# Projection work of the attention passes dealt out differently, with later constants and merged waits

**Profiler page.** How to read it: one execution, slowest core, us unless ns; L and a number is a source line. 1 busy time by engine, 2 the same in 40 slices (tenths; PEclk the granted TensorE clock), 3 DMA queues, 4 the chain that set the end, 5 groups by cost and what they waited for, 6 DMA issues and landing times.

```text
span 1304.8 us, 26451 instructions; the slowest of 8 cores (1295.9 to 1304.8 us)
## 1 busy us (share of the span) xinstructions
PE 1248.8 (96%) x9968; PEld 676.3 (52%) x9968; DVE 446.8 (34%) x807; ACT 706.6 (54%) x792; POOL 182.8 (14%) x258
## 2 busy tenths in 40 slices
PE   4989999999999999999988999999999999999997
PEld 2645756656657566565444544444444444444443
DVE  1444243343443334424242575212221222132123
ACT  0058878888788898888998755111112211301123
POOL 2002112122021111211323010210011011101100
PEclk9999999999999999999998999999999999999999
DMA  9922323323233232223673023850245134504512
GB/s 151 165 38 50 58 51 59 59 58 59 42 66 58 50 66 43 50 47 61 138 178 99 10 74 121 284 158 19 81 148 157 67 108 150 163 31 132 159 49 112
DMA packets 39447, 119.83 MB, mean 92 GB/s; under 512 B 13344, under 2 KB 13344, under 8 KB 37152
## 3 DMA queue, kind: packets, MB, share of 16 engines
q0 software_dynamic: 24672, 100.68, 32.7%
q1 hardware_dynamic: 14656, 17.47, 4.2%
HBM read 145.13 MB, written 27.39 MB: 132 GB/s over the span
## 4 chain that ended last, share of the span: by engine, by line
PE 87%; ACT 5%; DMA 3%; issue 2%; DVE 2%; POOL 0%; DVEq 0%; ACTq 0%; POOLq 0%
PE pp L354 20%; PE ops L678 16%; PE dps L1130 13%; PE gps L1076 13%; PE ups L1070 13%; PE sps L628 9%; ACT pt L636 5%; DMA xb<-xP 3%; PE dps L975 3%; PE pp L312 1%; PE tps L1001 0%; PE pp L273 0%; DVE pt L656 0%; PE pp L291 0%; DVE sq L418 0%
## 5 line engine op out<-in xcount | busy, mean ns | idle before, releaser
L636 ACT ACTIVATE pt<-sps,cbias 128x1024 bf16<-128x1024 f32 x544 | 571.5, 1118 | 92.8 <-PE sps L628 87.0
L678 PE MATMUL ops<-pt,vbuf 64*65 64x512 bf16 (+3 forms) x2560 | 331.0, 346 | 7.3 <-DVE pt L656 4.1
L1082 ACT ACTIVATE sgb<-gps 128x512 bf16<-128x512 f32 x96 | 57.3, 597 | 369.5 <-PE gps L1076 369.5
L628 PE MATMUL sps<-qbuf,kbuf 64*128 64x512 bf16 (+3 forms) x1280 | 220.6, 347 | 12.3 <-ACT pt L636 11.2
L678 PEld LDWEIGHTS ops<-pt,vbuf 64*65 64x65 bf16 x2560 | 153.3, 108 | 91.0 <-issue 26.3
L354 PE MATMUL pp<-xb,wkq 64*128 64x512 bf16 x1344 | 187.5, 379 | 4.1 <-DVE kbuf L370 2.5
L1070 PE MATMUL ups<-x1T,wgu 128*128 128x512 bf16 x768 | 181.4, 379 | 0.0
L1076 PE MATMUL gps<-x1T,wgu 128*128 128x512 bf16 x768 | 181.4, 379 | 0.0
L1130 PE MATMUL dps<-wd,hbuf 128*128 128x512 bf16 x768 | 166.4, 379 | 0.0
L1085 DVE SCALAR_TENSOR_TENSOR hbuf<-ups,sgb 128x512 bf16<-128x512 f32 x96 | 66.4, 692 | 260.7 <-ACT sgb L1082 260.7
L720 POOL TENSOR_TENSOR ofm<-ostg,lb 64x512 bf16<-64x512 f32 x64 | 82.2, 1284 | 365.0 <-DMA lb<-linvd 362.6
(11 more groups left out here) (71 smaller groups left out, 604.9 us busy)
## 6 DMA issues: line engine op xcount, KB each, us to landing
wgu<-wgub POOLq DMA_DIRECT2D x96, 512.0 KB, 3.8
wgub<-wguP POOLq DMA_DIRECT2D x24, 512.0 KB, 5.8
xb<-xP POOLq DMA_DIRECT2D x8, 1024.0 KB, 36.8
lb<-linvd SPq DMA_DIRECT2D x32, 256.0 KB, 3.6
x<-xtok POOLq DMA_DIRECT2D x16, 512.0 KB, 5.8
yout<-x SPq DMA_DIRECT2D x15, 512.0 KB, 2.6
wdb<-wdP POOLq DMA_DIRECT2D x12, 512.0 KB, 5.8
wd<-wdb POOLq DMA_DIRECT2D x6, 1024.0 KB, 6.6
```

What stands on the lines that cost most here:

```text
L628: mm = pe.matmul(buf[:, h * 512 + so:h * 512 + so + w], kt[r, kb * 128:kb * 128 + 128], qt[r, g * 512 + q0:g * 512 + q0 + w], start=True, ...
L636: exp_at[j] = s_act.inc(act.activation(pt[j % NPT][:, :], buf[:, :], AF.Exp, bias=cbias[p % 2][:, 0:1]))
L678: mm = pe.matmul(ops[:, h * 512 + q0:h * 512 + q0 + w], vt[r, c0:c0 + 65], pt[j % NPT][r, h * 512 + so:h * 512 + so + w], start=(s["first" ...
L1082: gps_free[0] = s_act.inc(act.activation(sgb[j][:, :], gps[:, :], AF.Silu, scale=QS))
```

**Old kernel.**

| what | value |
|---|---|
| measured time | 1306.36 us |
| profiled execution, its own time | 1305.8 us |
| its span, slowest core (all cores) | 1304.8 us (1295.9 to 1304.8) |
| TensorE matmul busy | 1248.8 us, 96% |
| ScalarE busy | 706.6 us, 54% |
| VectorE busy | 446.8 us, 34% |
| GpSimd busy | 182.8 us, 14% |
| matmul share of the chain that ended last | 87% |

**Reference program.**

```python
Q, K, V = proj(Wq), proj(Wk), proj(Wv)       # x: 4 x 4096 x 1024, 16 heads of 64
O = softmax(causal(Q K^T / 8)) V
x = layernorm(x + O @ Wo.T)
h = silu(x @ wg.T) * (x @ wu.T)              # int32 weights / 127, hidden 3072
x = layernorm(x + h @ wd.T)
```

**Patch.**

- Of the 48 V groups of passes 2 to 7, the passes 0 to 6 take 7, 7, 8, 7, 7, 8 and 4 (before: 8 in each of 0 to 5, none in 6). A group may now land after its pass has begun: the wait for V is made bank by bank.
- The last pass's K groups 6 and 7 (keys that only its last bank reads) move from pass 6 into pass 7. The bound of pass 7 is made first over the keys 0 to 3071, and once more over all keys for the last bank alone, in the other `cbias` buffer.
- A period takes one filler group and not two halves of different ones (`midway`), and `LIGHT` lists the periods of each pass that take one piece only.
- `firsts` waits once for the newest probabilities of its steps, and not once a step.
- The masks, the identity and `self4` are loaded after the last block of x has landed, and not at the start.
- Four pieces of Wo and the loads of tiles 8 to 15 of x move with the late K groups; the third V weight is loaded ahead of pass 0.

```diff
--- before.py
+++ after.py
@@ -205,9 +205,6 @@
         s_cv = Sem(st, nc, "s_cv")
 
 
-        s_ini.inc(sp_q.dma_start(mk[:, :], maskd), 16)
-        s_ini.inc(sp_q.dma_start(ident[:, :], identd), 16)
-        s_ini.inc(sp_q.dma_start(self4[:, :], selfd), 16)
         dve.memset(onesb[:, :], 1.0)
         dve.memset(onesf[:, :], 1.0)
         dve.memset(epsc[:, :], EPS)
@@ -241,6 +238,11 @@
         load_wq(1)
         load_wv(1)
 
+        wait(sp_q, s_xb[NTS - 1], 16)
+        s_ini.inc(sp_q.dma_start(self4[:, :], selfd), 16)
+        s_ini.inc(sp_q.dma_start(mk[:, :], maskd), 16)
+        s_ini.inc(sp_q.dma_start(ident[:, :], identd), 16)
+
         att_ps = ExitStack()
         sps = [att_ps.enter_context(nc.psum_tensor(f"sps{i}", [128, 1024], F32))
                for i in range(2)]
@@ -254,6 +256,7 @@
         pp_free = [0, 0]
         pp_turn = [0]
         opened = [None]
+        midway = [False]
 
         def next_pp():
             if opened[0] is not None:
@@ -262,7 +265,7 @@
             return pp_turn[0] % 2
 
         k_ready, q_ready, v_ready, c_ready = {}, {}, {}, {}
-        v_done = {0: 2 * NTS}
+        v_done, v_seen = {0: 2 * NTS}, {}
 
         def k_group(p, ts):
             i = next_pp()
@@ -363,6 +366,7 @@
                 if c == NCH - 1:
                     opened[0] = new
                 if c % 4 == 3:
+                    midway[0] = (c < NCH - 1)
                     yield PIECE
 
         def k_begin(p, ts):
@@ -410,22 +414,24 @@
         act_c = [0]
         e8_free = [0]
 
-        def squares(p, part):
+        def squares(p, part, halves=(0, 1)):
             src = (kbuf[p % 2][:, 0:2048], kbuf[p % 2][:, 2048:4096], qbuf[p % 2][:, :])[part]
             wait(dve, s_dve, max(k_ready[p], q_ready.get(p, 0)))
             wait(dve, s_pe, sq_free[0])
-            for h in range(2):
+            for h in halves:
                 s_dve.inc(dve.tensor_mul(sq[:, h * 1024:(h + 1) * 1024],
                                          src[:, h * 1024:(h + 1) * 1024],
                                          src[:, h * 1024:(h + 1) * 1024]))
             sq_at[0] = s_dve.n
 
-        def norms(p, part):
+        def norms(p, part, slices=(0, 1, 2, 3)):
+
             i = next_pp()
             wait(pe, s_dve, max(pp_free[i], sq_at[0], preset))
             for j in range(4):
                 mm = pe.matmul(pp[i][32 * j:32 * j + 32, :], onesb[:, :],
-                               sq[:, j * 512:(j + 1) * 512], start=True, stop=True)
+                               sq[:, slices[j] * 512:(slices[j] + 1) * 512],
+                               start=True, stop=True)
             s_pe.inc(mm)
             sq_free[0] = s_pe.n
             wait(dve, s_pe, s_pe.n)
@@ -434,7 +440,7 @@
             nrm_at[part] = s_dve.n
 
         def spread(p):
-            wait(dve, s_ini, s_ini.n)
+            wait(dve, s_ini, 48)
             wait(dve, s_dve, s_dve.n)
             wait(dve, s_pe, e8_free[0])
             s_dve.inc(dve.tensor_max(red[:, 0:1], red[:, 0:1], red[:, 1:2]))
@@ -461,8 +467,10 @@
             wait(act, s_act, s_act.n)
             act_c[0] = s_act.inc(act.activation(kq[:, 0:2], kq[:, 2:4], AF.Exp, scale=0.5))
             wait(dve, s_act, s_act.n)
-            c_ready[p] = s_dve.inc(dve.scalar_tensor_tensor(
-                cbias[p % 2][:, 0:1], kq[:, 0:1], -1.0, kq[:, 1:2],
+
+            again = p in c_ready
+            c_ready["all" if again else p] = s_dve.inc(dve.scalar_tensor_tensor(
+                cbias[(p + again) % 2][:, 0:1], kq[:, 0:1], -1.0, kq[:, 1:2],
                 op0=ALU.mult, op1=ALU.mult))
 
         pending = []
@@ -492,28 +500,30 @@
                 pending.append((tick[0] + 1 + every * k, lambda t=t, n=s_pe.n: x1_load(t, n)))
             pending.sort(key=lambda e: e[0])
 
+
+        VALUES = [7, 7, 8, 7, 7, 8, 4]
+        v_list = [(v, ts, h) for v in range(1, NPASS // 2) for ts in range(NTS) for h in range(2)]
+
         def filler(p):
 
 
 
             n = p + 1
-            v = (p + 2) // 2
-            groups = []
-            if 2 * v < NPASS:
-                lo = 0 if p % 2 == 0 else NTS // 2
-                groups = [(v, ts, h) for ts in range(lo, lo + NTS // 2) for h in range(2)]
+            last = n == NPASS - 1
 
             def some_values(count):
                 for _ in range(count):
-                    if groups:
-                        yield from v_begin(*groups.pop(0))
-
-            yield from k_begin(n, 0)
-            if p % 2 == 0 and 0 < p and v < NPASS // 2:
-
-                wait(pool, s_pe, s_pe.n)
-                load_wv(v)
-            for ts in (1, 2, 3):
+                    if v_list and v_left[0] > 0:
+                        v_left[0] -= 1
+                        v, ts, h = v_list.pop(0)
+                        yield from v_begin(v, ts, h)
+                        if (ts, h) == (0, 0) and v == 2:
+
+                            wait(pool, s_pe, s_pe.n)
+                            load_wv(3)
+
+            v_left = [VALUES[p]]
+            for ts in (0, 1, 2, 3):
                 yield from k_begin(n, ts)
             yield from q_begin(n, 0)
             squares(n, 0)
@@ -521,28 +531,27 @@
             norms(n, 0)
             yield LAST
             yield from k_begin(n, 4)
-            if n == NPASS - 1:
+            if last:
                 x_done(range(0, 4), 5)
-            for ts in (5, 6, 7):
-                yield from k_begin(n, ts)
+            yield from k_begin(n, 5)
+            if not last:
+                yield from k_begin(n, 6)
+                yield from k_begin(n, 7)
             yield from q_begin(n, 2)
-            squares(n, 1)
+            if last:
+                squares(n, 1, (0,))
+            else:
+                squares(n, 1)
             yield from q_begin(n, 3)
-            norms(n, 1)
+            norms(n, 1, (0, 1, 0, 1) if last else (0, 1, 2, 3))
             yield LAST
-            if groups:
-                yield from some_values(1)
-            else:
-                yield from turn_on(None)
+            yield from some_values(1)
             squares(n, 2)
-            if n == NPASS - 1:
-
-                x_done(range(4, 8), 8)
             if n + 2 < NPASS:
                 wait(pool, s_pe, s_pe.n)
                 load_wk(n + 2)
                 load_wq(n + 2)
-            yield from some_values(2)
+            yield from some_values(2 if not last else 1)
             norms(n, 2)
             spread(n)
             yield LAST
@@ -551,7 +560,26 @@
             yield LAST
             yield from some_values(1)
             roots(n)
-            yield from some_values(3)
+            yield from some_values(8)
+            if last:
+
+                yield from k_begin(n, 6)
+                wait(pool, s_pe, s_pe.n)
+                for piece in (6, 7, 1):
+                    wo_load(piece)
+                yield from k_begin(n, 7)
+                yield from turn_on(None)
+                wait(pool, s_pe, s_pe.n)
+                wo_load(0)
+                squares(n, 1, (1,))
+                x_done(range(4, 8), 5)
+                yield LAST
+                norms(n, 1, (2, 3, 2, 3))
+                spread(n)
+                yield LAST
+                gather_max(n)
+                yield LAST
+                roots(n)
 
         def fillers():
             for p in range(NPASS - 1):
@@ -582,10 +610,11 @@
 
         def fill(pieces_now):
 
+
             for _ in range(pieces_now):
                 if next(work, None) != PIECE:
                     return False
-            return True
+            return midway[0]
 
         norms(0, 2)
         squares(0, 1)
@@ -595,6 +624,8 @@
         spread(0)
         for _ in v_group(0, NTS - 1, 1):
             pass
+        wait(pool, s_pe, s_pe.n)
+        load_wv(2)
         gather_max(0)
         roots(0)
 
@@ -606,7 +637,8 @@
                 for n, (segs, mask) in enumerate(bs):
                     plan.append(dict(p=p, g=g, unit=p * NBANK + g, segs=segs, mask=mask,
                                      first=(n == 0), last=(n == len(bs) - 1),
-                                     opens=(g == 0 and n == 0)))
+                                     opens=(g == 0 and n == 0),
+                                     late=(p == NPASS - 1 and g == NBANK - 1)))
         exp_at = {}
         pt_at = {}
         pv_at = {}
@@ -620,7 +652,7 @@
             kt, qt = kbuf[p % 2], qbuf[p % 2]
             if j >= 2:
                 wait(pe, s_act, exp_at[j - 2])
-            if s["opens"]:
+            if s["opens"] or s["late"] and s["first"]:
                 wait(pe, s_dve, max(k_ready[p], q_ready[p]))
             for kb, q0, w, so in s["segs"]:
                 for h in range(2):
@@ -633,8 +665,10 @@
             wait(act, s_pe, s_pe.n)
             if s["opens"]:
                 wait(act, s_dve, c_ready[p])
+            if s["late"] and s["first"]:
+                wait(act, s_dve, c_ready["all"])
```

(31 more changed lines are left out.)

**Estimate beforehand.** TensorE was taken to pace passes 0 to 5, ScalarE 603 to 696 us, where 12 us of empty TensorE bound the gain. Gains of 7.6, 1 (start) and 1 (clock), 2 given back: 1306 becomes about 1298 us, range 1286 to 1306.

**Effect.** Run time stayed within half a per cent, down by 0.35%.

The changed kernel takes 1301.62 us (median; lowest 1300.75) against 1305.88 us before (median; lowest 1304.54): ratio 0.9965, 95% interval 0.9956 to 0.9973. The medians differ by 4.3 us. Some executions, of up to 1481.3 us, ran with one die or both at a lower granted clock; apart from the two medians above, which are over all eleven, no time or ratio in this document contains them.

The account below looks back on a forecast made before the run.

Parts of the forecast that it names:

- 1 us for the clock: Between 603 and 696 us TensorE's clock averages 0.96; its dip should shrink, gaining 1 us.
- Four V groups out of passes 0 to 5: Passes 0 to 5, paced by TensorE, lose four V groups of 1.91 us each: 7.6 us gained.
- Pass 6 gives back 2 us: Pass 6 and the second bound, with ScalarE near its limit, give back 2 of the 11 us moved.
- Two K groups into pass 7, where the filler had nothing to do: Two K groups, 3.8 us, leave pass 6 and fill the start of pass 7, where the filler was idle.
- the way to 1309 us: Pass 7's last bank waits for late keys and bound, ScalarE starves about 10 us; kernel ends at 1309 us.
- Constants, forecast 1 us: At the start, 0.4 MB of constants, 2.7 us of transfers, load later; the first matmul waits for x: 1 us gained.
- The single wait: One wait for the first halves gains or loses at most 1 us; waits for exponents total 11.2 us.

**Why the prediction was right in its total and wrong in its terms.**

The forecast was 1298 us in a range of 1286 to 1306: 7.6 us gained by four V groups that leave passes 0 to 5, 2 given back in pass 6, 1 gained by the later constants and 1 by the clock. The measured time is 1301.6 us, ratio 0.9965. Direction and range were right; the reason was not. The V groups lost time, the largest gain is missing from the sum, and the total came out near the forecast in part by luck. When the attention ends (median over the cores of one execution each, us):

| kernel | end of the attention |
|---|---|
| before, two executions | 748.2, 748.7 |
| before, with x tiles 8 to 15 loaded from the third bank of the last pass on | 744.5 |
| before, with the two late K groups, their second bound, their x and Wo loads, the period rule | 741.3 |
| the same with the merged wait and the late constants, two executions | 742.8, 744.1 |
| the changed kernel: the same with the V groups dealt out and the light periods | 746.4 |

**Main cause.** The largest single gain comes from the start of the last pass, and there from transfers. A pass takes its queries in four banks; `ops` collects a bank and a staging buffer takes it over. In the kernel before, loads of x tiles (512 KB each) run beside the small copies that return a bank's sums; a 4 KB copy took 7.6 us to land on the slowest core. That held a staging buffer, VectorE could not empty `ops`, TensorE stood 0.8 to 4.9 us on every core, and on 12 of 16 profiled cores it ran 3.4 or 6.8 us at half clock from there. With these x loads alone begun later and everything else as before, the kernel took 0.9967 of its time (0.9954 to 0.998), pass 7 fell from 82.5 and 83.1 to 79.3 us, and no core lost its clock there. The change moves the same loads, along with its late K groups, and has neither the wait nor the half clock there. That the loads alone gain as much as the whole change doesn't make them its only gain: the late K groups add 3.2 us (744.5 to 741.3), and merged wait, constants and V dealing give back 5.1 (741.3 to 746.4).

**Why the slowest core gained and the fastest didn't.** The wait and the half clock differ from core to core, and the metric is the slowest. In the mean of the timed runs the fastest core took 1296.5 us before and 1296.4 after, the slowest 1305.1 and 1300.5. The forecast read one core, saw its mean clock of 0.96 from 603 to 696 us, and put 1 us for the clock. For the clock alone that was near: in the kernel before, the third bank took 24.8 us on the four cores that kept their clock and 25.8 to 26.7 on the twelve others, so 0.9 to 1.9 us. What the sum lacks is the wait ahead of it: the second bank took 13.9 to 18.1 us, against 13.1 on all cores with the x loads later.

Not all clock was won back. Right behind the attention, near 755 us, another 3.4 us at half clock show on 6 of the 16 cores of the kernel before, on 5 of 8 of the changed one and on 2 of 8 with the x loads alone moved; these cores need 553.1 to 553.7 us from the end of the attention to the end, the others 551.5 to 551.9. Core 1 of the changed kernel:

```profile
755.90:758.70 2.80, 2.80 (x11) 1.15 (x9) 1.06 (x3) 2.00 (x5) 0.00 (x0) 0.50 0.91 348
```

No run was made on this.

**Four V groups out of passes 0 to 5, forecast 7.6 us.** Passes 0 to 5 do get shorter, by half of that or a little more: with V dealt as before pass 5 ended at 588.2 and 587.3 us, in the changed kernel at 583.4, so 3.9 to 4.8 us. A group of 1.9 us taken from a pass won about 1 us. What fills the rest was not isolated; the change also made two periods light in four of these passes, and no run took that back by itself.

**Pass 6 gives back 2 us. This step failed:** pass 6 gave back 4 (82.5 us for 78.5), although two K groups had left it. I took 603 to 696 us for one ScalarE-bound stretch whose idle TensorE time could take work for nothing. Split at the end of pass 6 (here 668.70 us) on the slowest core of the kernel before (us, then busy time of TensorE, its weight loads, VectorE, ScalarE and GpSimd, the granted clock, DMA share and GB/s):

```profile
589.90:668.70 78.80, 71.85 (x670) 37.04 (x667) 30.06 (x55) 69.95 (x71) 21.93 (x29) 1.00 0.50 106
668.70:700.00 31.30, 24.26 (x192) 11.31 (x194) 6.66 (x13) 27.76 (x28) 7.67 (x9) 0.89 0.58 153
```

and of the changed kernel:

```profile
586.30:668.80 82.50, 77.32 (x793) 43.45 (x791) 29.01 (x56) 70.31 (x71) 21.11 (x28) 1.00 0.50 105
668.80:700.00 31.20, 25.95 (x221) 12.22 (x219) 11.00 (x22) 30.22 (x32) 7.85 (x10) 1.00 0.40 98
```

In pass 6 ScalarE was busy only 69.95 of 78.80 us: it did not set the pace over the whole pass. It did only behind that, busy 20.04 of 20.50 us up to 689.20, and there, in 27 of the 93 us, lay half of the free time of TensorE that the forecast had counted (6.3 of 12.1 us), with the low clock (0.89). The V groups went into pass 6. Every group paid its price in pass 6: without the four V groups it took 74.6 and 74.8 us in place of 82.5 (7.7 to 7.9 us for 7.6 us of work), and with the two K groups put back 86.6 (4.1 us for 3.8). Part of that is how the work was spread: with 8 light periods in pass 6 in place of 18 it took 81.3 us. The V dealing as a whole therefore loses 2.3 to 3.6 us at the end of pass 7, and with the late K groups put back and the rest of the change kept the kernel was slower than before, ratio 1.0024 (1.0014 to 1.0034).

**Two K groups into pass 7, where the filler had nothing to do.** Right: pass 6 gains their 3.8 us (78.5 to 74.6 and 74.8) and pass 7 takes them almost for nothing, 80.0 us against 79.3 with the x loads later and no K groups. The wait of the last bank for its late keys and bound, the way to 1309 us, didn't come: that bank took 35.6 us, and 35.5 before. With the late K groups, their loads and the period rule alone, V, waits and constants as before, the attention ended 7 us earlier than before and the only timed run that counts took 1295.9 us, 9 us under the kernel before. The rest of the change gave most of this back, the V dealing foremost.

**Constants, forecast 1 us.** The first matmul starts at 14.3 us (median of the cores) and not at 15.1 and 14.9. But on the slowest core VectorE then waits 2.25 us for the last of the constants, on two others 0.4 us, on the other five not at all:

```profile
73.51 0.53 POOL L226 DMA_DIRECT2D wvb<-wvP  x1 [5.13 <-PE pp L315]
73.55 0.16 DVE L446 TENSOR_TENSOR red<-red 128x1 f32<-128x1 f32 x1 [2.25 <-DMA ident<-identd]
```

ScalarE begins on the first bound at 74.1 us (median) in place of 75.0 and 74.5: 0.4 to 0.9 us are gained.

**The single wait, forecast plus or minus 1 us.** It was priced from 11.2 us of waits for exponents, and these are the waits of the score matmuls, which the merge doesn't touch; at the product with V the trace of before has only 4.1 us of waits for masked probabilities. The 11.2 us fell to 7.0, but not by the merge: with the late K groups alone they are 8.2 us, and 8.0 and 8.2 with the merged wait besides. As for the merge, the kernel with a wait for each step (and early constants) ended its attention at 741.3 us where the same kernel with merged waits and late constants ended at 744.1 and 742.8, although its first bound came earlier. So the merged wait probably costs something, 1.5 us or more; this is one execution against two that differ by 1.3 us, it was never run by itself, and it stays open.

**The clock.** The profile's rows show the level granted. On the slowest core of the kernel before it is 1.00 ahead of the 1.79 us wait (688.77 to 690.56 us), and within it and behind it 0.50, so 1.2 GHz and not 2.4:

```profile
685.00:688.70 3.70, 2.12 (x20) 0.93 (x16) 0.00 (x0) 3.70 (x5) 2.19 (x2) 1.00 0.06 13
689.20:690.50 1.30, 0.00 (x0) 0.00 (x0) 1.22 (x1) 1.05 (x2) 0.36 (x1) 0.50 0.17 32
690.00:694.00 4.00, 3.44 (x18) 1.58 (x20) 0.42 (x1) 1.51 (x3) 0.00 (x0) 0.50 0.68 198
```

On nine of the twelve cores the clock fell while TensorE still stood, on three within 1.1 us after. The length of the wait doesn't decide it: the four cores that kept their clock had waited 0.8 to 1.0 us, the other twelve 0.8 to 4.9. Nor is the wait the only way to it: with Wo loaded late as well and the wait gone, two of eight cores fell at the same place. So 12 of 16 cores with the wait stand against 2 of 16 without. The Trainium skill, "TensorE: Matmul & The Clock Gate", section "What's actually happening", says that a gate passes a share of the clock pulses according to how busy TensorE has been; the levels and the order (TensorE idle, then half clock) agree with that. The Trainium skill, "DMA: Bandwidth & Descriptors", section "Issuing engines are not separate DMA queues", says that transfers issued by different engines run on the same DMA engines and interleave; the 4 KB copies issued by SyncE agree, 7.6 us beside GpSimd's x loads and 3.4 to 3.7 without them (slowest cores). No run tells whether they wait for the DMA engines or for the memory.

**What to carry to other kernels.**

When work is moved into another stage, take the busy time of both engines of exactly that stage: an average over the border of two passes showed for the first a bound that only the start of the second had. When the slowest core sets the time, compare cores before pricing anything: what a wait is worth is what it takes from the slowest core, and here the fastest core gained nothing. Before a wait is priced, see whose it is: the waits for exponents here belonged to other matmuls than those the change touched. And look at what a change moves along with it: here big loads that moved out of the way of 4 KB copies gained by themselves as much as the whole change did, and of the other parts one gained and the rest lost more.

**What was not expected of the hardware.**

A 4 KB copy takes 7.6 us to land beside 512 KB loads and 3.4 us without (slowest cores), and that chain of three small transfers reaches TensorE across two other engines. A stop of TensorE of 0.8 to 4.9 us, after a stretch in which it was busy 15.56 of 20.50 us (slowest core), came with a half-clock stretch on 12 of 16 cores, which cost 0.9 to 1.9 us more. Where that stop was taken away, with a busy share much the same, none of 8 cores had one in one kernel (15.07 of 19.00 us on the slowest core) and 2 of 8 in the other (12.37 of 16.00 us on one of these two).
